# Writing out the loops of a gated linear attention and mixture-of-experts kernel

## The edit

Every hardware loop of the three stages becomes a Python loop, which writes its body out as many times as it runs. The numbers of group, ring, tile and pair are then constants, and so are the counts of the waits and the offsets that were computed from them. The experts and the rows of the tiles are still read into registers when the kernel runs. The operations, their order on each engine and their buffers stay.

```diff
@@ sync, stage 1
-            with sp.Fori(1, G - 1) as g:
+            for g in range(1, G - 1):
                 group(g)
@@ tensor, stage 1
             for half in range(HALVES):
-                with pe.Fori(half * CH + (half == 0), half * CH + CH) as g:
+                for g in range(half * CH + (half == 0), half * CH + CH):
                     group(half, g)
@@ scalar, stage 1
-            with act.Fori(1, G) as g:
+            for g in range(1, G):
                 group(g)
@@ gpsimd, stage 1
-            with pool.Fori(1, G) as g:
+            for g in range(1, G):
                 group(g)
@@ vector, stage 1
-                with dve.Fori(half * CH + (half == 0), half * CH + CH) as g:
+                for g in range(half * CH + (half == 0), half * CH + CH):
                     group(g, half)
@@ slots_of, stage 2 (sync, scalar, vector, gpsimd)
-            with engine.Fori(1, TILES // RING) as j:
+            for j in range(1, TILES // RING):
                 several(j)
@@ tensor, stage 2
-            with pe.Fori(1, TILES // RING) as j:
+            for j in range(1, TILES // RING):
                 several(j)
@@ pairs_of, stage 3 (scalar)
-            with engine.Fori(1, G // 2) as j:
+            for j in range(1, G // 2):
                 for u in range(2):
                     body(j * 2 + u, u)
@@ middle, stage 3 (sync, tensor, gpsimd, vector)
             if G > 4:
-                with engine.Fori(1, G // 2 - 1) as j:
+                for j in range(1, G // 2 - 1):
                     for u in range(2):
                         body(j * 2 + u, u)
```

## The program it belongs to

```python
def attention(x):                       # 16 heads of 64
    xn = layer_norm(x) * gamma + beta
    Q, K, V = xn @ WQ.T + bQ, xn @ WK.T + bK, xn @ WV.T + bV
    gate = silu(xn @ Wg.T + bg)
    alpha = sigmoid(alpha_logit)        # a decay for each head and feature
    for t in tokens:                    # a scan, with a 64x64 state for each head
        h = alpha * h + k[t] (outer) v[t]
        o[t] = q[t] @ h
    return x + (o * gate) @ WO.T + bO
def ffn(x):                             # 8 experts of hidden width 256, top 2, and a shared one
    shared = (silu(x @ sw1) * (x @ sw2)) @ sw3
    w, idx = top_k(softmax(x @ rw + rb), 2);  w = w / w.sum()
    routed = sum over the 2 chosen e of  w_e * (silu(x @ ew1[e]) * (x @ ew2[e])) @ ew3[e]
    return shared + routed
x = plain_layer_norm(x + attention(x))
x = plain_layer_norm(x + ffn(x))
```

## The kernel as it stood

| what | value |
|---|---|
| time, median of 3 runs (lowest to highest) | 1726.72 us (1726.47 to 1727.33) |
| the profiled execution: its own time, its span | 1731.05 us, 1729.0 us |
| TensorE busy, share of the span | 1560.9 us, 90% |
| VectorE, GpSimd, ScalarE busy | 964.9, 866.1, 407.9 us |
| TensorE busy from 58 to 200 us, from 200 to 600 us | 136.31 of 142 us, 378.80 of 400 us |
| TensorE busy from 1330 to 1600 us (stage 2) | 241.57 of 270 us |
| TensorE busy from 1600 to 1729 us (mostly stage 3) | 99.85 of 129 us |
| granted TensorE clock, 408 to 412, 412 to 416, 416 to 420 us | 1.00, 1.00, 0.73 |
| granted TensorE clock, 420 to 424, 424 to 428, 428 to 432 us | 0.50, 0.92, 1.00 |
| instruction queue q8 | 164 packets, 2.69 MB, 0.7% of 16 DMA engines |

### Its profile

One profiled execution on the slowest core, in us unless ns is written; L12 is line 12 of the kernel. 1 busy time (PEld: TensorE's weight loads), 2 busy tenths in 40 slices (PEclk: granted clock), 3 DMA queues, 4 the chain that ended last, 5 costly groups with the idle time before them and its releaser, 6 DMA issues. The chain is left out here.

```text
span 1729.0 us, 49254 instructions
## 1 busy us (share of the span) xinstructions
PE 1560.9 (90%) x18603; PEld 1094.6 (63%) x18604; DVE 964.9 (56%) x2432; ACT 407.9 (24%) x903; POOL 866.1 (50%) x1051
## 2 busy tenths in 40 slices
PE   5999999998999899999999999999945989898886
PEld 3777666676767677676767676676732555555453
DVE  6566555565656465666656566565652333333487
ACT  1121112121212212121212212122212444443211
POOL 5445454545555455546556454555451444444455
PEclk9999999999999999999999999999976999999998
DMA  4000000000000100000010000000021222222343
GB/s 177 2 20 12 24 15 20 15 20 15 20 30 10 28 12 23 15 20 15 22 31 10 26 11 24 14 20 15 20 79 44 63 65 63 62 65 60 102 165 136
DMA packets 58000, 68.70 MB, mean 40 GB/s; under 512 B 10176, under 2 KB 42306, under 8 KB 57568
## 3 DMA queue, kind: packets, MB, share of 16 engines
q1 hardware_dynamic: 48480, 46.16, 8.9%
q0 software_dynamic: 8480, 17.13, 3.1%
q10 hardware_dynamic: 864, 2.63, 0.4%
HBM read 37.74 MB, written 28.66 MB: 38 GB/s over the span
## 5 line engine op out<-in xcount | busy, mean ns | idle before, releaser
L486 POOL TENSOR_TENSOR qd<-q_sb,q_decay 128x512 f32<-128x512 f32 (+3 forms) x516 | 429.8, 863 | 448.5 <-ACT q_sb L419 442.1
L419 ACT ACTIVATE q_sb<-ps_qg,bq_sb 128x512 f32<-128x512 f32 x129 | 88.6, 687 | 709.8 <-PE ps_qg L243 709.8
L1019 POOL DMA_INDIRECT y_dram<-ye,xs x136 | 133.6, 982 | 179.7 <-DVE ye L1008 133.6
L772 DVE TENSOR_TENSOR att<-ps_a,mask 128x512 int32<-128x512 int32 x256 | 164.7, 685 | 58.7 <-PE ps_a L269 58.7
L252 PEld LDWEIGHTS ps_kv<-wv_sb,xnT 128*128 128x128 f32 x1032 | 125.5, 191 | 88.3 <-DVE kd L601 87.8
L783 DVE SCALAR_TENSOR_TENSOR state<-state,pw,ps_s 64x256 f32<-64x256 f32 x256 | 122.5, 478 | 104.4 <-PE ps_s L287 102.6
L613 DVE TENSOR_TENSOR v_sb<-ps_kv,bv_sb 128x512 f32<-128x512 f32 x129 | 89.0, 690 | 143.6 <-PE ps_kv L252 143.6
L539 POOL DMA_INDIRECT xs_dram<-erows,slot x128 | 126.0, 984 | 69.0 <-issue 34.8
L243 PE MATMUL ps_qg<-xnT,wq_sb 128*128 128x512 f32 x258 | 154.6, 683 | 1.0 <-issue 1.0
L269 PE MATMUL ps_a<-qd,kd 64*32 64x96 f32 (+3 forms) x8192 | 146.4, 243 | 8.1 <-issue 8.1
L601 DVE SCALAR_TENSOR_TENSOR kd<-ps_kv,bk_sb,k_decay 128x512 f32<-128x512 f32 x129 | 96.6, 749 | 93.6 <-PE ps_kv L247 93.1
(11 more groups left out here) (178 smaller groups left out, 2192.8 us busy)
## 6 DMA issues: line engine op xcount, KB each, us to landing
xs<-xs_dram SPq DMA_DIRECT2D x144, 66.0 KB, 1.8
state<-y_dram SPq DMA_DIRECT2D x16, 512.0 KB, 3.7
x_in<-x SPq DMA_DIRECT2D x17, 256.0 KB, 3.2
x_res<-x SPq DMA_DIRECT2D x16, 256.0 KB, 2.8
x_dram<-erows SPq DMA_DIRECT2D x16, 256.0 KB, 2.6
kbar<-x_dram SPq DMA_DIRECT2D x16, 256.0 KB, 3.9
out<-v_sb SPq DMA_DIRECT2D x16, 256.0 KB, 2.1
xs_dram<-pad SPq DMA_DIRECT2D x39, 66.0 KB, 1.9
```

Source lines behind the costliest of these rows:

```text
L486: last = pool.tensor_tensor(qd[a][:, u], q_sb[:, u, :, BL * a:P], decay, ALU.mult)
L772: dve.tensor_tensor(att[:, h].bitcast(I32), ps_a[h][:].bitcast(I32), mask[:].unsqueeze(1).to_broadcast([P, NB, P]), ALU.bitwise_and)\
L1019: pool.indirect_dma_start(out=y_dram, out_offset=bass.IndirectOffsetOnAxis(xs[:, v, P:P + 1].bitcast(U32), 0), in_=ye[:, v, :], in_offset= ...
```

## On the chip

The kernel now needs 4.6% less time.

The changed kernel takes 1645.79 us (median of 4 runs, 1644.23 to 1649.58) against 1726.6 us for the kernel before on the same chip: ratio 0.954, 95% interval [0.9518, 0.9562]. The forecast was 1649 us. The profiled execution is the slowest of the four, 1649.58 us.

A forecast was written before the change was run, and what follows sets the result against it. The prediction took TensorE to bound stages 1 and 2. From 1726.7 us it took 67 us for stage 1, 6 us for stage 2 and 5 us for stage 3, giving 1649 us, range 1632 to 1672 us.

The forecast's parts named there:

- The pauses of stage 1: Where TensorE jumps back between groups of stage 1, it waits for code, not data: 14 idle times, 40.4 us.
- The lower clock: After a pause at a group boundary, TensorE's clock falls to 0.50 for some 4 us, paying the pause again.
- The size of stage 1: 14 groups take 1099.30 us, at 73.72 us each 1032.1 us; nearly all the 67 us of 13 jumps goes.
- Stage 2: TensorE's gap between rings mostly stays, 1.40 us for 1.80 us: 0.4 us saved at 15 jumps, 6 us.
- The other engines: Engines other than TensorE lose only register work off the path; nothing counted.
- The 5 us that the prediction set down for stage 3: TensorE pauses at several pair boundaries, 2.23 us in one; four would be 9 us, about half counted as saved.
- The rival: Longer VectorE, ScalarE and GpSimd streams stall on fetching, each group pays two pauses: another 67 us, 1794 us; slower, chance 0.04.

## Looking back

### Why the prediction was right, and where a step missed

The forecast was 1649 us in a range of 1632 to 1672; the kernel took 1645.79 us. The main cause is that TensorE, which bounds stage 1, no longer jumps back over the long body of a group. Each of the 13 jumps held its sequencer for about 3.6 us. With TensorE's loops alone written out and those of the other four engines kept, 14 groups took 1036.0 us, as in the changed kernel, where they took 1099.3 us before.

**The pauses of stage 1: right.** The step was that TensorE waits there for code, not data. Two runs bear out that it is the jump over a long body. With TensorE's loops of stage 1 put back over two groups in a turn, so that it jumped 5 times in place of 13, the 14 groups took 18.2 us more than written out; groups without a jump took 73.7 us, though the counts of their waits were still computed from the loop's register. With a loop of two turns round an empty instruction at the 13 places, jumps in a short body, the kernel took 1646.56 us: they cost nothing. That it is code is seen in the instruction queue that carries TensorE's code. Over the 14 groups it moved 145 packets of 16 KB with the loops and 118 written out, while in the short loop of stage 2, from 1345 to 1600 us, no instruction packet moved at all. So the body of a group was brought in again in each turn, with about two packets more for each jump, and that of a ring was not.

The Trainium skill, in "Runtime: NRT & Kernel Launch", section "Instruction fetch mechanics", says that prefetch is sequential and that a taken branch to a target outside the window held must wait for a fetch; it puts TensorE's instruction memory at 2,048 instructions. This case agrees with the wait: a turn over a group has 1,060 matmuls, as many weight loads and some 60 register, wait and branch instructions in the trace, some 2,180 in all, and its jump takes 3.6 us, where the ring (238) and the pair (108) take 0.2 us. The runs do not tell at what length between 238 and 2,180 the wait begins.

**The lower clock: right, but the price is not the whole pause again.** The step was that a pause is paid again at half speed. At a jump of the kernel before the granted clock was 0.50 for 4 us, 1.2 GHz, and over the 14 groups it was 0.97; after the change it is 1.00. The pauses came to 39.2 us and the longer matmuls to 23.9 us, six tenths of it. That the pause brings the lower clock, and not the new code, was shown by a run with loops of 12 turns round an empty instruction at the 13 places: TensorE stood 3.5 us at each with no code brought in anew, and the 14 groups took 53.8 us more than written out, 37.0 us idle and 16.8 us in longer matmuls.

**The size of stage 1: right, 4 us too large.** The prediction took 73.72 us for a group without a jump, from the one boundary between the two loops, and so 67 us in all; 63.1 us were gained. Straight code takes some 73.95 us: its boundaries keep a wait of 0.64 us for GpSimd, where the boundary that was read had one of 0.42 us. The last group takes 74.77 us.

**Stage 2: mis-sized.** The prediction took 0.4 us for each ring, the difference between a jump and the entry of the loop, 6 us together. It was 11.6 us. The gap at the entry, 1.40 us, was taken as what reading the experts needs; written out, it is about 1.0 us at all rings, where 15 of the 16 gaps had been 1.63 to 1.80 us. The loop's register work was in the entry gap too: a ring has 60 register operations in the trace with the loop and 44 without. It is not code, as no instruction packet moved in this loop from 1345 to 1600 us, and it is TensorE's own: with TensorE alone written out stage 2 took 288.6 us, against 287.4 us.

**The other engines: wrong.** The prediction counted nothing for them. With TensorE alone written out the kernel took 1656.73 us, some 11 us more by the medians than with all loops written out and 7.9 us more by the profiled executions. Of the 7.9 us, 6.3 lie in stage 3, which took 114.5 us so, as before the change. The 5 us that the prediction set down for stage 3 was near in size, but it read them from TensorE's pauses there, and those did not go with TensorE's loop: the wait for VectorE at the pairs was 8.5 us before, 9.9 us with TensorE alone written out, and 5.5 us with all loops written out. Which engine's loop they come from was not tried. Stage 3 took from 103.9 to 108.8 us in the profiles of four kernels that have no loop there, so this part is uncertain by some microseconds.

**The rival: it did not come.** The way to the other side was that the longer streams of VectorE, ScalarE and GpSimd stall on fetching. The 14 groups took 1036.2 us with those streams written out and 1036.0 us with their loops kept, and stages 2 and 3 were shorter with them written out (287.4 against 288.6 us, 108.2 against 114.5 us).

That the total came within 3 us of the forecast is in part luck: stage 1 was put 4 us too high, stage 2 5.6 us too low, and the gain of stage 3 was near its size for another reason than the one given.

### What to carry to other kernels

In this kernel a hardware loop was cheap where its body was short, and dear on the bounding engine where the body was long. Look up the branch's own duration in the trace (0.2 us or 3.6 us here), and multiply by the jumps; that is an upper bound for the pauses at the boundaries, 47 us here, as matmuls still under way and a wait for GpSimd hide behind it. Look too whether the instruction queues move while the loop runs. Then add the time at the lower clock behind each pause, here 0.45 to 0.6 us for each microsecond of pause. A boundary at which the same kernel does not jump tells beforehand what straight code will take, here to 0.2 us in 74. Writing out the loops of the engine that bounds got some 70 of the 81 us.

### What the runs showed of the hardware that was not expected

A taken branch of TensorE took 0.2 us in a short body and 3.6 us in the body of a group. The branches of the other engines took 0.04 to 0.07 us taken or not, in stage 1 too, where their bodies are long in time but have far fewer instructions, at most 167 in a turn.

In the first loop of stage 1 each of the 6 jumps had a second pause (8.1 of the 39.2 us, up to 2.1 us), in the middle of the matmuls of L269; the second loop, the same work, had none, nor had a kernel with two groups in each turn of TensorE's loops. What decides it was not tried.

In stage 1 the waits whose count TensorE computes from the loop's register cost nothing that can be seen: groups with them and no jump took 73.7 us, with a wait of 0.43 us for GpSimd at the boundary, and groups with constants 73.95 us, with one of 0.64 us. Why the second wait is longer was not tried.
